# Prologue of a graph attention layer: denominator columns, s1 columns, factor scaling and the maximum over partitions move to other engines

**Profiler page.** How to read it: one execution, slowest core, us unless ns; L and a number is a source line. 1 busy time by engine, 2 the same in 40 slices (tenths; PEclk the granted TensorE clock), 3 DMA queues, 4 the chain that set the end, 5 groups by cost and what they waited for, 6 DMA issues and landing times.

```text
span 993.4 us, 24325 instructions
## 1 busy us (share of the span) xinstructions
PE 955.3 (96%) x8487; PEld 837.3 (84%) x8611; DVE 882.2 (89%) x1202; ACT 638.6 (64%) x806; POOL 724.8 (73%) x1027
## 2 busy tenths in 40 slices
PE   4887999999999999999999999999999999999997
PEld 2466788888888888888888888888888888888886
DVE  7899998898899888988998888988998889889984
ACT  5766676666666776666667766666667766666670
POOL 5257987768886877777887768778877877778800
PEclk9999999999999999999999999999999999999999
DMA  7445588879987988889887879888987988898720
GB/s 256 181 191 214 198 326 321 291 279 334 343 294 252 339 327 301 290 307 346 284 313 295 313 268 342 296 329 285 332 297 295 331 291 304 307 344 300 298 101 16
DMA packets 92605, 281.43 MB, mean 283 GB/s; under 512 B 48432, under 2 KB 56752, under 8 KB 60848
## 3 DMA queue, kind: packets, MB, share of 16 engines
q0 software_dynamic: 76800, 251.84, 69.5%
q1 hardware_dynamic: 15792, 29.44, 8.0%
HBM read 276.89 MB, written 4.19 MB: 283 GB/s over the span
## 4 chain that ended last, share of the span: by engine, by line
PE 89%; DVE 7%; issue 1%; ACT 1%; POOL 1%; DMA 1%; SPq 0%; DVEq 0%
PE acc_plus L1045 44%; PE acc_minus L1046 44%; DVE uv L602 1%; POOL uv L325 1%; DVE hn L873 1%; DVE edge L723 1%; DMA uv<-in_x_dram 1%; DVE plus L756 0%; DVE code L746 0%; DVE uv L686 0%; DVE edge L736 0%; DVE uv L667 0%; SPq L276 0%; DVE scaled_plus L873 0%; DVE s1col L708 0%
## 5 line engine op out<-in xcount | busy, mean ns | idle before, releaser
L1045 PE MATMUL acc_plus<-uv,plus 128*128 128x258 f16 x4096 | 904.4, 273 | 10.5 <-POOL uv L325 8.2
L1046 PE MATMUL acc_minus<-uv,minus 128*128 128x258 f16 x4096 | 904.3, 273 | 0.0
L270 POOL DMA_DIRECT2D raw<-in_adj_dram x960 | 664.1, 713 | 174.0 <-DVE edge L736 132.3
L414 ACT ACTIVATE code<-s2row,s_now 128x1024 int8<-128x1024 f32 x480 | 508.7, 1136 | 63.6 <-DVE plus L756 62.6
L1045 PEld LDWEIGHTS acc_plus<-uv,plus 128*128 128x128 fp8e4 x4096 | 401.3, 98 | 60.2 <-POOL uv L325 11.3
L1046 PEld LDWEIGHTS acc_minus<-uv,minus 128*128 128x128 fp8e4 x4096 | 401.4, 98 | 48.8
L736 DVE TENSOR_SCALAR edge<-raw 128x4096 uint8<-128x4096 int32 x124 | 280.3, 2302 | 9.2 <-issue 9.2
L756 DVE STREAM_TRANSPOSE plus<-code 128x1024 uint32<-128x1024 uint32 x128 | 159.3, 1245 | 56.1 <-PE acc_minus L1046 51.2
L746 DVE SCALAR_TENSOR_TENSOR code<-code,edge 128x1024 uint32<-128x1024 uint32 x128 | 156.4, 1222 | 8.0
L444 ACT ACTIVATE hn<-hn 128x256 f32<-128x256 f32 x32 | 13.3, 417 | 206.3 <-DVE hn L800 206.3
L761 DVE TENSOR_SCALAR minus<-plus 128x1024 uint32<-128x1024 uint32 x128 | 91.2, 712 | 4.4
(11 more groups left out here) (113 smaller groups left out, 310.6 us busy)
## 6 DMA issues: line engine op xcount, KB each, us to landing
raw<-in_adj_dram POOLq DMA_DIRECT2D x960, 256.0 KB, 4.6
raw<-in_adj_dram SPq DMA_DIRECT2D x64, 128.0 KB
raw<-in_adj_dram SPq DMA_DIRECT2D x32, 256.0 KB
uv<-in_x_dram SPq DMA_DIRECT2D x16, 256.0 KB, 5.0
hn<-in_x_dram SPq DMA_DIRECT2D x32, 128.0 KB, 3.7
out_dram<-hn SPq DMA_DIRECT2D x32, 128.0 KB, 4.2
w_sb<-in_L_gnn_W_dram SPq DMA_DIRECT2D x1, 64.0 KB, 3.2
a_sb<-in_L_gnn_a_dram SPq DMA_DIRECT2D x2, 0.5 KB, 2.8
```

Source lines behind the costliest of these rows:

```text
L270: eng.dma_start(raw_rows[q][32 * g:32 * g + 32, s, :], adj_view[g, q // 2, 2 * (q % 2) + s, n, :, :, :]).then_inc(landed, 16)
L414: act.activation(code[:, slot, s * CC:(s + 1) * CC], s2row[:, h * CC:(h + 1) * CC], ACT.Sign, bias=bias).then_inc(signs_ready, 1)
L1045: pe.matmul(acc_plus[par][:, 0:2 * R], plus8[slot][:, gr % NT, k, :], uv[:, j, 0:2 * R], **ends)
L1046: ins = pe.matmul(acc_minus[par][:, 0:2 * R], minus8[slot][:, gr % NT, k, :], uv[:, j, UW:UW + 2 * R], **ends)
```

**Starting point.**

| what | value |
|---|---|
| time, median of 3 runs | 996.4 us (994.31 to 996.86) |
| time of the profiled execution | 995.24 us |
| its span | 993.4 us |
| mean granted clock of PE, share of full | 0.991 |
| PE busy | 955.3 us (96%) |
| DVE busy | 882.2 us (89%) |
| POOL busy | 724.8 us (73%) |
| ACT busy | 638.6 us (64%) |
| memory traffic over the span | 283 GB/s |

**Reference program.**

```python
h0 = maximum(layernorm(x), 0.0)
h  = h0 @ W
s1 = h @ a[:128, 0];  s2 = h @ a[128:, 0]
e  = leaky_relu(s1[:, None] + s2[None, :], 0.2)
att = softmax(where(adj > 0, e, -9e15), axis=1)
out = x + elu(att @ h)
```

**Patch.** The maximum of s2 over all nodes was taken by DVE over four rows of 512 (`s2_largest`) and then over partitions by POOL. Now DVE takes it over the turned s2, PE multiplies the broadcast column by the identity into PSUM, and DVE takes the maximum of that. The scaling of the factors (`bscaled`) and the high denominator columns go to ACT, the low denominator columns to POOL, the s1 columns to ACT. `first_edges(1)`, the column means and some sign passes change their places. Cut: names of semaphores and two counts of steps.

```diff
...
@@ -172,6 +171,7 @@
         s1_ps = acc_plus[1]
         misc_ps = acc_minus[1]
         mean_ps = acc_minus[1][:, 0:F]
+        max_ps = acc_minus[1][:, F:2 * F]
         s1b_ps = acc_minus[1][:, 512 - NS * NB:512]
 
 
...
@@ -318,6 +319,15 @@
 
             return 2 * (gr + 1) - lows_dve(gr)
 
+        def den_columns(h, column):
+
+            sets = slice(NJ // NH * h, NJ // NH * (h + 1))
+            return uv[:, sets, :].rearrange("p j (w c) -> p j w c", c=UW)[:, :, :, column]
+
+        def den_values(h):
+
+            return bexp[:, :, NJ // NH * h:NJ // NH * (h + 1)].rearrange("p w j -> p j w")
+
         def low_part(eng, gr, w):
 
             lo = uv[:, NK * gr:NK * gr + NK, UW * w + R:UW * w + R + F]
@@ -387,9 +397,15 @@
                 pool.wait_ge(edge_dve, CH * n + q - CH + 1)
                 load_rows(pool, n, q, adj_landed_pool[q])
 
-            pool.wait_ge(s2_step, 1)
-            pool.partition_all_reduce(small[:, 1:2], small[:, 0:1], P, RMAX).then_inc(s2max_ready, 1)
+            def den_lows(h):
+
+                pool.wait_ge(den_high, h + 1)
+                pool.tensor_tensor(den_columns(h, R + F), den_values(h), den_columns(h, F), ALU.subtract)\
+                    .then_inc(den_low, 1)
+
             for gr in range(G):
+                if gr % NT == 0:
+                    den_lows(gr // NT)
                 for w in range(1 if gr in LOW_DVE else 2):
                     pool.wait_ge(high_ready, 2 * gr + w + 1)
                     low_part(pool, gr, w).then_inc(low_pool, 1)
@@ -487,6 +503,7 @@
                 if gr in (10, 14):
                     s2_rows(gr // 4 - 2)
             act.wait_ge(minus_one, 1)
+            act.activation(small[:, 12:13], small[:, 7:8], ACT.Exp)
             for gr in (G - 2, G - 1):
                 if gr not in DVE_EVACS:
                     evacuate(gr)
@@ -494,10 +511,21 @@
             act.wait_ge(s2_copied, 2)
             signs(0, 0, (0,))
             s2_rows(2)
-
-            act.activation(small[:, 12:13], small[:, 7:8], ACT.Exp)
             s2_rows(3)
-            signs(0, 0, (1,))
+            signs(0, 0, (1, 2))
+
+            def den_highs(h):
+
+                act.wait_ge(bexp_ready, 3)
+                act.activation(den_columns(h, F), den_values(h), ACT.Copy).then_inc(den_high, 1)
+
+            def s1_columns():
+
+                act.wait_ge(s1bias_ready, XP)
+                for s in range(NS):
+                    rows = slice(32 * s, 32 * s + 32)
+                    ins = act.activation(s1col[rows, :], s1bias[rows, :, s], ACT.Copy)
+                ins.then_inc(s1col_ready, 1)
 
             def high_parts(gr):
 
@@ -507,13 +535,19 @@
                                    uv32[gr % UVR][w], ACT.Copy).then_inc(high_ready, 1)
 
             act.wait_ge(s2_turned_parts, XP)
-            act.wait_ge(s2_step, 3)
+            act.wait_ge(s2_step, 2)
             act.activation(bexp[:, 0, :], s2_turned[:, :, 0], ACT.Exp, bias=small[:, 4:5]).then_inc(bexp_ready, 1)
             act.activation(bexp[:, 1, :], s2_turned[:, :, 0], ACT.Exp, bias=small[:, 5:6],
                            scale=ALPHA).then_inc(bexp_ready, 1)
-            signs(0, 0, (2, 3))
+            act.wait_ge(weights_step, 7)
+            act.wait_ge(bexp_ready, 2)
+            act.activation(bscaled[:, :, :], bexp[:, :, :], ACT.Copy, scale=small[:, 8:9]).then_inc(bscaled_ready, 1)
+            signs(0, 0, (3,))
+            act.wait_ge(bscaled_ready, 1)
+            act.activation(bexp[:, :, :], bexp[:, :, :], ACT.Copy, scale=FP16_TOP).then_inc(bexp_ready, 1)
 
             high_parts(0)
+            den_highs(0)
             signs(0, 1, (0,))
             high_parts(1)
             signs(0, 1, (1,))
@@ -527,6 +561,10 @@
             high_parts(6)
             signs(0, 2, (3,))
             high_parts(7)
+            act.wait_ge(h_mm, G // 2)
+            act.wait_ge(mean_mm, 1)
+            den_highs(1)
+            s1_columns()
             high_parts(8)
             signs(0, 3, (0, 1))
             high_parts(9)
...
@@ -580,6 +618,8 @@
         def _(dve):
             dve.memset(ones[:, :], 1.0).then_inc(ones_ready, 1)
             dve.memset(small[:, 7:8], -1.0).then_inc(minus_one, 1)
+            dve.memset(small[:, 9:10], -1.0).then_inc(minus_one, 1)
+            dve.memset(small[:, 10:11], -ALPHA).then_inc(minus_one, 1)
 
             step = [0]
 
@@ -654,6 +694,8 @@
                 dve.tensor_scalar(h_bound[:, :], small[:, 3:4], 1e-30, None, ALU.max).then_inc(weights_step, 1)
                 dve.wait_ge(weights_step, 5)
                 dve.reciprocal(small[:, 6:7], h_bound[:, :]).then_inc(weights_step, 1)
+                dve.wait_ge(weights_step, 6)
+                dve.tensor_scalar(small[:, 8:9], small[:, 6:7], FP16_TOP, None, ALU.mult).then_inc(weights_step, 1)
 
             def s1_turn(i):
 
@@ -674,42 +716,34 @@
                 dve.tensor_copy(by_quarter(s1bias[:, :, :].rearrange("p b s -> p (b s)"), i),
                                 by_quarter(s1b_ps, i)).then_inc(s1bias_ready, 1)
 
-            def s2_largest(i):
+            def s2_largest():
+
+                dve.wait_ge(s2_turned_parts, XP)
+                dve.reduce_max(small[:, 0:1], s2_turned[:, :, 0], AX.X).then_inc(s2_step, 1)
+
+            def s2_shifts():
+
+                dve.wait_ge(max_mm, 1)
+                dve.reduce_max(small[:, 1:2], max_ps, AX.X).then_inc(s2max_ready, 1)
+                dve.wait_ge(s2max_ready, 1)
+                dve.wait_ge(minus_one, 3)
+                dve.tensor_scalar(small[:, 4:6], small[:, 9:11], small[:, 1:2], None, ALU.mult).then_inc(s2_step, 1)
+
+            def s2_turn(i):
 
                 dve.wait_ge(s2_copied, i + 1)
-                dve.reduce_max(small[:, 8 + i:9 + i], s2row[:, 512 * i:512 * (i + 1)], AX.X).then_inc(s2_maxima, 1)
-
-            def s2_turn(i):
-
                 if i == 0:
                     wait_normalised(dve, GP - 1)
                 dve.transpose(s2_turned[:, 16 * i:16 * (i + 1), :].rearrange("p (t k) a -> p t k a", k=NK),
                               s2row[:, 512 * i:512 * (i + 1)].rearrange("p (t b k) -> p t k b", b=32, k=NK))\
                     .then_inc(s2_turned_parts, 1)
 
-            def denominators(h):
-
-                sets = slice(NJ // NH * h, NJ // NH * (h + 1))
-                for w in range(2):
-                    dve.tensor_scalar(uv[:, sets, UW * w + F], bexp[:, w, sets], FP16_TOP, None,
-                                      ALU.mult).then_inc(den_ready, 1)
-                dve.wait_ge(den_ready, 4 * h + 2)
-                for w in range(2):
-                    dve.scalar_tensor_tensor(uv[:, sets, UW * w + R + F], bexp[:, w, sets], FP16_TOP,
-                                             uv[:, sets, UW * w + F], ALU.mult, ALU.subtract)\
-                        .then_inc(den_ready, 1)
-
             def constants():
 
 
-                dve.wait_ge(s1bias_ready, XP)
-                for s in range(NS):
-                    rows = slice(32 * s, 32 * s + 32)
-                    ins = dve.tensor_copy(s1col[rows, :], s1bias[rows, :, s])
-                ins.then_inc(s1col_ready, 1)
                 dve.wait_ge(s1col_ready, 1)
                 dve.tensor_scalar(zmax[:, 0, :], s1col[:, :], small[:, 1:2], None, ALU.add).then_inc(s2_step, 1)
-                dve.wait_ge(s2_step, 4)
+                dve.wait_ge(s2_step, 3)
                 dve.tensor_scalar(zmax[:, 1, :], zmax[:, 0, :], 1.0 - ALPHA, 0.0, ALU.mult, ALU.min)\
                     .then_inc(s2_step, 1)
                 dve.tensor_scalar(zmax[:, 2, :], zmax[:, 0, :], ALPHA - 1.0, 0.0, ALU.mult, ALU.min)\
@@ -824,41 +858,21 @@
             inverse_roots(2)
             variances(3)
             inverse_roots(3)
-            s2_largest(0)
             s2_turn(0)
             s1_turn(0)
             evacuate((11,))
             s1_copy(0)
             first_edges(0)
             evacuate((13,))
-            s2_largest(1)
             s2_turn(1)
             evacuate((15,))
+            s2_turn(2)
+            s2_turn(3)
+            s2_largest()
+            s1_turn(1)
+            s2_shifts()
             first_edges(1)
-            s2_largest(2)
-            s2_turn(2)
-            s2_largest(3)
-            dve.wait_ge(s2_maxima, XP)
-            dve.reduce_max(small[:, 0:1], small[:, 8:12], AX.X).then_inc(s2_step, 1)
-            s2_turn(3)
-            dve.wait_ge(s2max_ready, 1)
-            dve.tensor_scalar(small[:, 4:5], small[:, 1:2], -1.0, None, ALU.mult).then_inc(s2_step, 1)
-            dve.tensor_scalar(small[:, 5:6], small[:, 1:2], -ALPHA, None, ALU.mult).then_inc(s2_step, 1)
-            s1_turn(1)
-            wait_evacuated(dve, G - 1)
-            dve.reduce_sum(colmean[:, :], colsum[:, :], AX.X).then_inc(mean_step, 1)
-            dve.wait_ge(mean_step, 1)
-            dve.tensor_scalar(colmean_rep, ones[:, :], colmean[:, :], 1.0 / N,
-                              ALU.mult, ALU.mult).then_inc(mean_step, 1)
```

(46 more changed lines are left out.)

**Predicted.** VectorE's program before the loop was taken as the bound, with TensorE filling the loop. 5.8 us from denominators and s1 columns, plus 0.5 early, less 0.5 for the next limit, gave about 5.8 us: 990.6 us, range 987.0 to 994.8.

**Outcome.** The kernel needs nearly the same time, 0.34% less.

The changed kernel takes 992.3 us (median of 7 runs, 990.55 to 992.91) against 995.39 us before in the same comparison: a ratio of 0.9966, interval 0.9957 to 0.9976. The profiled execution took 992.82 us, its span is 990.8 us. The gain is about 3.1 us; 5.8 us was forecast.

A forecast was written before the change was run, and what follows sets the result against it.

The forecast's parts named there:

- the two main terms of the sum: Before the loop, from 57.5 us: denominators' second half 3.40 us and four s1 columns 2.63 us leave VectorE, about 5.8 counted.
- The loop keeps its length and only starts earlier: In the loop: TensorE is busy for all of 846.00 us, so it ends earlier only by starting earlier.
- VectorE sets the pace before the loop: From 57.5 to 113 us: VectorE busy 53.42 of 55.50 us; TensorE's idle time, about 10 us, is the most recoverable.
- The prediction took off 0.5 us for it: Before the loop: 0.5 us deducted for what TensorE and GpSimd make the next limit once VectorE is relieved.
- The denominators, 3.40 us of VectorE: Before the loop, from 57.5 us: the second half of the denominators leaves VectorE, 1.19 + 2.21 = 3.40 us.
- The s1 columns, 2.63 us counted nearly in full: Before the loop, from 57.5 us: four s1 columns leave VectorE, 2.63 us, less only an allowance for overlap.
- ScalarE and GpSimd absorb the work: From 57.5 to 113 us: ScalarE and GpSimd, busy 35.91 and 43.35 of 55.50 us, should absorb VectorE's work.
- The way to the other side: Before the loop: GpSimd becomes the limit, two stalls, displaced edges exposed, 1000.5 us; slower by over 0.3% given 0.07.
- Little from the early part: Before 57.5 us: saved maxima and displaced edges about cancel; denominators' first half and earlier first masks give perhaps 1 us.
- The forecast of 0.5 us: Before 57.5 us: net gain of 0.5 us, after GpSimd's low parts take some of perhaps 1 us back.

The follow-up runs named there:

- the early part alone: Changed kernel with the second half of the denominators and the s1 columns put back on VectorE: 995.21 us, ratio 0.9995 (0.9982 to 1.0009) against the kernel before.

**Why the prediction was right, and why the gain was only half of the forecast.**

The kernel became 0.34% faster (ratio 0.9966, 0.9957 to 0.9976; 992.3 against 995.39 us). The main cause is that the second half of the denominator columns left VectorE: that part alone gave 0.9975 (0.9962 to 0.9988), some 2.5 us. The s1 columns alone (0.9995, 0.9983 to 1.0007) and the early part alone (0.9995, 0.9982 to 1.0009) gave nothing that can be told from zero. The time lies in the stated range, and the way to it was seen rightly; but the two main terms of the sum, 3.40 and 2.63 us, came through as about 2.2 and 0.7 us, because most of both was VectorE waiting for GpSimd and not work. That the total still fell inside 987.0 to 994.8 us owes something to the width of that range. The 990.6 us were counted from 996.4 us, a median of three runs; the comparison's own is 995.39.

- **The loop keeps its length and only starts earlier: right.** TensorE is busy for 844.86 of the 846 us from 139 to 985 us and ends earlier. The loop's first weight load moved from 113.30 to 110.68 us, 2.62 us, and the span from 993.4 to 990.8 us.
- **VectorE sets the pace before the loop: right, but with only 0.7 us of lead.** In both kernels the loop's first product waited for VectorE, for a mask and the addition behind it. TensorE's weight loads stood idle there for 0.75 us before the change and for 0.72 us after it. Close behind VectorE came GpSimd's last low part and TensorE's products; as GpSimd works on what VectorE has scaled, its end moved along, from 107.33 to 104.72 us. When VectorE was freed of 2 us more, by letting GpSimd wait for three small operations, the kernel took 994.79 us (0.9988, 0.9979 to 0.9997), slower than with the change alone: VectorE's edge passes came earlier, lay on GpSimd's last two low parts (6.37 instead of 4.77 us), and TensorE waited for these. With one of these low parts moved to VectorE the kernel took 991.71 us (0.9953, 0.9940 to 0.9965). So GpSimd's tail is a limit almost as near as VectorE. The prediction took off 0.5 us for it.
- **The denominators, 3.40 us of VectorE: counted as work, but about 2.6 us of it was a wait, and about 2.2 us came through.** The first half of the denominators, the same four operations, took 0.34 + 0.47 = 0.81 us where GpSimd was idle. Directly behind the removed operations VectorE was 3.02 us early all the same, since the scalings that follow, which read h from PSUM, did not take the wait over. Then a code operation took 2.02 instead of 1.21 us beside a GpSimd operation, the mask waited 1.05 us for TensorE's products, and a mask operation gave 0.84 us back. At the place of the s1 columns VectorE was 1.91 us ahead (86.81 against 88.72 us), after being 0.25 us late ahead of the denominators. With this part alone the loop started 2.5 us earlier, of which 0.36 us was there ahead of the place.
- **The s1 columns, 2.63 us counted nearly in full: this term was mis-sized most, 0.7 us came through.** About 2 us of it was no work. Two of the four copies ended within 0.1 us of a low part on GpSimd; with the copies gone, two `zmax` operations behind them went from 0.20 and 0.19 us to 1.17 and 1.20 us and ended within 0.05 us of the same kind of operation. With GpSimd held still there they took 0.19 us each. The time of the copies was mostly a wait for GpSimd, and the next operations inherited it. Behind them VectorE was 2.60 us ahead (89.28 against 91.88 us), 0.7 us more than ahead of them, and 2.62 us is what the loop's start gained.
- **ScalarE and GpSimd absorb the work: right.** The low columns took 0.49 us on GpSimd, where VectorE had spent 2.21 us on them, most of it waiting. The way to the other side, GpSimd as the limit and 1000.5 us, did not come about. The prediction gives no terms for that price: two low parts of 3.08 instead of 1.17 us and an exposed edge pass of 2.29 us would make 6.1 us, 1002.5.
- **Little from the early part: right.** VectorE's edge pass of 2.29 us moved behind the maximum, and VectorE waited 2.40 us for the s2 rows where the pass had stood. It reached the third group's scaling at 58.52 us, against 58.27 before. The forecast of 0.5 us is within what the runs can't tell from zero.

The Trainium skill bears on the third and fourth point: "SBUF — State Buffer", section "SBUF: two separate sides", says that VectorE and GpSimd share a pair of ports under an exclusive lock: a GpSimd operation, or one of VectorE in a two-port mode or with two SBUF inputs, holds it for the whole instruction, while the other blocks. The traces agree: 1.17 us beside GpSimd and 0.19 us without it for the same instruction, and no difference (1.27 and 1.28 us) for the scalings, which have one input in PSUM. "Perfetto Trace Analysis", section "Optimizing Scalar/DVE Operations", warns that moving work between these two engines might not help for that reason. Here it helped both ways, 2.5 us for the second half of the denominators, whose low columns went to GpSimd and whose high columns went to ScalarE, and 3.1 us for a low part given back, against the kernel in which GpSimd waits.

Open: that most of the denominators' time was a wait, and that the scalings do not take it over, is read from the traces of the kernels before and after, and no run changes either alone; whether the early part and the s1 columns are worth a few tenths of a microsecond each; and how much of the loss in the run with GpSimd waiting is the later low part and how much TensorE's clock, since no run separates the two.

**What to carry to other kernels.**

Before a small VectorE operation's duration is counted as a gain, compare it with the same operation elsewhere and with what GpSimd runs beside it: if it ends just as a GpSimd operation ends, its duration is mostly a wait. What removing it gives depends on what follows: a small operation in SBUF inherited the wait here, a scaling that reads PSUM did not. Where two engines reach a common point within less than a microsecond of each other, freeing one alone gives little, and can cost, if its earlier work then lies on the other's; move both.

**What the runs showed of the hardware.**

- Small VectorE operations in SBUF (128 x 64 float32) took 0.19 to 0.26 us, and 1.14 to 1.20 us when a GpSimd tensor operation was running. The wait goes the other way too: two low parts on GpSimd took 6.37 us beside edge passes of VectorE, where a single one beside VectorE's scalings took 1.17 us.
- VectorE's scalings of 128 x 512 float32 from PSUM did not show it: two took 1.27 us beside a GpSimd low part and 1.28 us with GpSimd idle.
- TensorE's products ran slower behind its two longest waits for GpSimd's last low parts. With GpSimd waiting for the three small operations, its granted clock after 3.15 us of waiting was 0.73 from 108 to 112 us, a mix of its two levels (1.2 and 2.4 GHz), and the products that had taken 5.2 us took 6.8 us; with these operations moved behind the edge passes instead (994.58 us), the clock after 4.19 us of waiting was 0.56 in that stretch. In the kernel after the change, where TensorE waited about 0.1 us at this place, it was 1.00.
